# Layer norms of a decoder block: the inverse deviation moves from ScalarE and VectorE to GpSimd

## The diff under test

A tile `power` is filled with -0.5. GpSimd waits for the statistics, adds eps to the variance and raises the sum to that power; ScalarE's two instructions and four of VectorE's five go. VectorE keeps the instruction that makes the shift from mean and inverse deviation. In both attention stages GpSimd does its part right behind the bias addition of the step, and VectorE's one instruction stands where the first of the five stood. The core of the diff, for the cross-attention (the first attention has the same, with the diff's own places) and the last stage:

```diff
             def step(st):
                 for pair in range(H // 2):
...
-                    if pair == 1:
-                        tail(spread, st)
...
-            def refine(st, n):
...
+            def center(st):
+
+                dve.wait_ge(rstd_ready, st.s + 1)
+                if st.since(2):
+                    dve.wait_ge(xn_ready, st.s - 1)
+                nc.vector.scalar_tensor_tensor(shift[:, st.par], mv[:, st.par, :, 0], -1.0, rstd[:, st.par],
+                                               ALU.mult, ALU.mult).then_inc(shift_ready, 1)
...
                     due = [(8, tail, statistics, st), (9, tail, collect, st),
-                           (11, tail, refine, st, 0), (12, tail, refine, st, 1), (13, tail, refine, st, 2),
-                           (14, tail, refine, st, 3), (14, tail, refine, st, 4),
+                           (11, tail, center, st),
...
+            def scales(st):
+
+                pool.wait_ge(stats_ready, st.s + 1)
+                if st.since(2):
+                    pool.wait_ge(xn_ready, st.s - 1)
+                alone(pool)
+                chain.link(nc.gpsimd.tensor_scalar(rstd[:, st.par], mv[:, st.par, :, 1], EPS, None, ALU.add))
+                nc.gpsimd.tensor_tensor(rstd[:, st.par], rstd[:, st.par], power[:], ALU.pow).then_inc(rstd_ready, 1)
+
...
             def step(st):
                 add_bias(st)
+                tail(scales, st)
                 if st.before(B - 1):
                     split_maxima(Step(st.s + 1, 1 - st.par, st.half + st.par, st.low + 1, st.high + 1))
                 tail(scatter if cross else low, st)
...
             for i in range(ROUNDS):
-                spread(i)
-                if i >= 1:
-                    norm(i - 1)
-            norm(ROUNDS - 1)
+                norm(i)
...
             for i in range(ROUNDS):
                 statistics(i)
                 if i >= 1:
-                    refine(i - 1)
-            refine(ROUNDS - 1)
+                    center(i - 1)
+            center(ROUNDS - 1)
+
+        @block.gpsimd
+        def _(pool):
+            chain = Chain(pool, pool_seq)
+            chain.link(nc.gpsimd.memset(power[:], -0.5))
+            for i in range(ROUNDS):
+                pool.wait_ge(stats_ready, i + 1)
+                chain.link(nc.gpsimd.tensor_scalar(rstd[:, part(i)], mv[:, part(i), 1], EPS, None, ALU.add))
+                nc.gpsimd.tensor_tensor(rstd[:, part(i)], rstd[:, part(i)], power[:], ALU.pow).then_inc(rstd_ready, 1)
```

More of the change, by code:

```diff
@@ L195, in first_attention @@
         mv = sb("mv", [P, 2, TT, 2])
-        lnv = sb("lnv", [P, 2, TT])
+        power = sb("power", [P, TT])
         rstd = sb("rstd", [P, 2, TT])
-        newton = sb("newton", [P, 2, TT])
         shift = sb("shift", [P, 2, TT])
@@ L671, in drain_v @@
                 nc.scalar.copy(vo[:].rearrange("p t n -> p (t n)"), m0[:]).then_inc(v2_drained, 1)
[L673 to L677, removed]
             def norm(st):
@@ L685, in norm @@
                     last = nc.scalar.activation(xn[:, st.par, t], total[:, t], ACT.Identity,
-                                                bias=shift[:, st.par, t:t + 1], scale=newton[:, st.par, t:t + 1])
+                                                bias=shift[:, st.par, t:t + 1], scale=rstd[:, st.par, t:t + 1])
                 last.then_inc(xn_ready, 1)
@@ L720, in step @@
                         tail(drain_v, st)
-            steps(act, step, back=4, chain=chain, per_pair=2)
+            steps(act, step, back=4)
             last = batch(B - 1)
-            spread(last)
             norm(last)
@@ L861, in step @@
                        (4, ahead, own_rest, st, 2, 0), (6, ahead, own_rest, st, 2, 1),
-                       (6, tail, refine, st, 0), (7, tail, refine, st, 1), (8, tail, refine, st, 2),
-                       (8, tail, refine, st, 3), (8, tail, refine, st, 4),
+                       (6, tail, center, st),
                        (10, turn_out, st, 0), (11, invert, st, 0), (12, divide, st, 0),
@@ L875, in step @@
                     what(*args)
-            steps(dve, step, back=4, chain=chain, per_pair=2 * (8 + 1 + 4))
+            steps(dve, step, back=4, chain=chain, per_pair=2 * (8 + 1))
             last = batch(B - 1)
@@ L881, in _ @@
             collect(last)
-            for n in range(5):
-                refine(last, n)
+            center(last)
             low_x(last)
@@ L957, in step @@
                     tail(low, st, b)
-            steps(pool, step, back=4, chain=chain, per_pair=2 * (2 + 3 + 3 + 2))
+            steps(pool, step, back=4, chain=chain, per_pair=2 * (2 + 3 + 3 + 2 + 1))
+            scales(batch(B - 1))
             for b in range(2):
@@ L1487, in gates @@
                 nc.scalar.activation(egap[:], gap[:], ACT.Exp).then_inc(egap_ready, 1)
[L1489 to L1493, removed]
             def norm(st):
@@ L1527, in step @@
                     drain_maxima(Step(st.s + 1, 1 - st.par, st.half + st.par, st.low + 1, st.high + 1))
-            steps(act, step, chain=chain, per_pair=2)
+            steps(act, step)
             last = Step(B - 1, 1, B // 2 - 1, B - 1, B - 1)
-            spread(last)
             norm(last)
@@ L1785, in step @@
                     what(*args)
-            steps(dve, step, chain=chain, per_pair=2 * (8 + 1 + 4 + (4 + 3 + 4 if cross else 0)))
+            steps(dve, step, chain=chain, per_pair=2 * (8 + 1 + (4 + 3 + 4 if cross else 0)))
             last = Step(B - 1, 1, B // 2 - 1, B - 1, B - 1)
@@ L1862, in step @@
                 tail(scatter if cross else low, st)
-            steps(pool, step, chain=chain, per_pair=8 if cross else 10)
+            steps(pool, step, chain=chain, per_pair=10 if cross else 12)
             last = Step(B - 1, 1, B // 2 - 1, B - 1, B - 1)
             if cross:
+                scales(last)
                 scatter(last)
@@ L2157, in finish @@
         mv = sb("mv", [P, NTOK, 2])
-        lnv = sb("lnv", [P, NTOK])
+        power = sb("power", [P, GROUP])
         rstd = sb("rstd", [P, NTOK])
-        newton = sb("newton", [P, NTOK])
         shift = sb("shift", [P, NTOK])
-        eps = sb("eps", [P, 1])
-        eps_set = sem("eps_set")
         loaded = [sem(f"loaded{i}") for i in range(ROUNDS)]
@@ L2166, in finish @@
         out_ready, stored = sem("out_ready"), sem("stored")
-        dve_seq, act_seq = sem("dve_seq"), sem("act_seq")
+        dve_seq, pool_seq = sem("dve_seq"), sem("pool_seq")
         block = ctx.enter_context(nc.Block())
@@ L2186, in _ @@
         def _(act):
-            chain = Chain(act, act_seq)
             nc.scalar.preload_act_table_set("natural_log_exp_and_others")
[L2189 to L2194, removed]
             def norm(i):
@@ L2199, in norm @@
                     last = nc.scalar.activation(out[:, t], x[:, t], ACT.Identity,
-                                                bias=shift[:, t:t + 1], scale=newton[:, t:t + 1])
+                                                bias=shift[:, t:t + 1], scale=rstd[:, t:t + 1])
                 last.then_inc(out_ready, 1)
             for i in range(ROUNDS):
-                spread(i)
-                if i >= 1:
-                    norm(i - 1)
-            norm(ROUNDS - 1)
+                norm(i)
         @block.vector
@@ L2211, in _ @@
             chain = Chain(dve, dve_seq)
-            nc.vector.memset(eps[:], EPS).then_inc(eps_set, 1)
             def statistics(i):
@@ L2221, in statistics, with center @@
                 last.then_inc(stats_ready, 1)
-            def refine(i):
+            def center(i):
                 dve.wait_ge(rstd_ready, i + 1)
[L2226 to L2232, removed]
+                nc.vector.scalar_tensor_tensor(shift[:, part(i)], mv[:, part(i), 0], -1.0, rstd[:, part(i)],
+                                               ALU.mult, ALU.mult).then_inc(shift_ready, 1)
             for i in range(ROUNDS):
```

## What the kernel has to compute

```python
def _layernorm(x, axis=-1, eps=1e-05):
    m = jnp.mean(x, axis=axis, keepdims=True)
    v = jnp.var(x, axis=axis, keepdims=True)
    return (x - m) / jnp.sqrt(v + eps)

x = _layernorm(x + _L0_attn_ref(x, ...), axis=-1)
x = _layernorm(x + _L0_xattn_ref(x, ctx_2048, ...), axis=-1)
x = _layernorm(x + _L0_ffn_ref(x, ...), axis=-1)
```

## The kernel as it stood

| | |
|---|---|
| time, median of 3 runs | 1678.91 us (1676.5 to 1679.1) |
| the profiled execution: time, span | 1682.08 us, 1680.3 us |
| busy TensorE (matmul) | 1487.4 us, 89% |
| busy VectorE | 1099.3 us, 65% |
| busy ScalarE | 824.0 us, 49% |
| busy GpSimd | 902.8 us, 54% |

### One profiled run, no edit

One profiled execution on the slowest core, in us unless ns is written; L12 is line 12 of the kernel. 1 busy time (PEld: TensorE's weight loads), 2 busy tenths in 40 slices (PEclk: granted clock), 3 DMA queues, 4 the chain that ended last, 5 costly groups with the idle time before them and its releaser, 6 DMA issues. The chain is left out here.

```text
span 1680.3 us, 39982 instructions
## 1 busy us (share of the span) xinstructions
PE 1487.4 (89%) x13020; PEld 1216.3 (72%) x13020; DVE 1099.3 (65%) x2623; ACT 824.0 (49%) x1599; POOL 902.8 (54%) x1026
## 2 busy tenths in 40 slices
PE   4699999999779899999998399999999999999990
PEld 3477777777534444454545399999999999999990
DVE  3366676676456778787785566757666675766744
ACT  2244444444325464554555355555555555655545
POOL 4244444434210212122222489898998989889980
PEclk8799999999867999999999699999999999999995
DMA  6256676565913644444541466666756566665545
GB/s 168 67 131 141 137 159 137 135 148 136 201 27 87 185 123 127 113 134 112 131 112 45 155 242 191 232 206 207 231 186 240 187 233 204 210 227 175 188 113 207
DMA packets 190409, 268.30 MB, mean 160 GB/s; under 512 B 36016, under 2 KB 164224, under 8 KB 175360
## 3 DMA queue, kind: packets, MB, share of 16 engines
q1 hardware_dynamic: 174192, 246.23, 49.6%
q0 software_dynamic: 14304, 18.75, 5.4%
q10 hardware_dynamic: 1840, 2.41, 0.5%
HBM read 188.70 MB, written 52.65 MB: 144 GB/s over the span
## 5 line engine op out<-in xcount | busy, mean ns | idle before, releaser
L1550 DVE TENSOR_REDUCE c_nm<-c_sm 128x1 f32<-128x333 f32 x512 | 242.0, 490 | 81.7 <-PE c_sm L1204 78.1
L2126 POOL TENSOR_TENSOR e_wd<-wd_raw,e_wd 128x512 fp32r<-128x512 f32 x156 | 238.1, 1526 | 12.7
L2071 DVE TENSOR_TENSOR e_h<-e_u,e_silu 128x512 f32<-128x512 f32 x156 | 106.3, 681 | 206.1 <-PE e_u L1981 206.0
L1451 ACT ACTIVATE c_pm<-c_st 128x512 f32<-128x512 f32 x256 | 139.7, 598 | 197.6 <-PE c_st L1226 197.2
L2051 DVE TENSOR_TENSOR gu_lo<-gu_raw,gu_hi 128x1024 fp32r<-128x1024 f32 x156 | 197.9, 1270 | 32.7 <-ACT gu_hi L2009 32.7
L2009 ACT CAST gu_hi<-gu_raw 128x1024 fp32r<-128x1024 f32 x156 | 163.4, 1049 | 78.4 <-PE e_u L1981 52.2
L1994 PE MATMUL e_y<-e_wd,e_h_hi 128*128 128x256 f32 x624 | 178.8, 287 | 0.8 <-POOL e_wd L2126 0.8
L1979 PE MATMUL e_g<-e_x_hi,gu_hi 128*128 128x256 f32 x624 | 175.1, 281 | 3.8 <-DVE e_h L2071 2.3
L2112 POOL DMA_INDIRECT scratch_sum<-e_y,e_home x78 | 155.2, 1989 | 41.4 <-issue 25.3
L1996 PE MATMUL e_y<-e_wd,e_h_lo 128*128 128x256 f32 x624 | 176.2, 282 | 0.0
L1995 PE MATMUL e_y<-e_wd,e_h_hi 128*128 128x256 f32 x624 | 175.7, 282 | 0.0
(11 more groups left out here) (210 smaller groups left out, 4102.9 us busy)
## 6 DMA issues: line engine op xcount, KB each, us to landing
gu_raw<-in_wg SPq DMA_DIRECT2D x39, 1024.0 KB, 6.9
gu_raw<-in_wu SPq DMA_DIRECT2D x39, 1024.0 KB, 9.5
wd_raw<-in_wd SPq DMA_DIRECT2D x39, 1024.0 KB, 4.7
qs<-b_own SPq DMA_DIRECT2D x192, 64.0 KB, 2.5
ks<-b_own SPq DMA_DIRECT2D x192, 64.0 KB, 2.8
e_xs<-scratch_xs SPq DMA_DIRECT2D x39, 260.0 KB, 8.2
ks<-scratch_k SPq DMA_DIRECT2D x32, 249.8 KB, 3.9
scratch_q<-b_planes SPq DMA_DIRECT2D x16, 384.0 KB, 2.9
```

The lines of the kernel that those rows point to most:

```text
L1550: nc.vector.reduce_max(nm[:, st.par, n // TT, n % TT:n % TT + 1], sm_bank[n % sms][:, 0:NK], AX.X, negate=True).then_inc(sm_drained, 1)
L2126: nc.gpsimd.tensor_tensor(wd[:, st.par, cut, 1], wd_raw[:, cut], wd[:, st.par, cut, 0], ALU.subtract).then_inc(wd_split, 1)
```

## Measured

Run time went up by 1.4%.

The changed kernel took 1708.95 us in the median of its runs against 1678.91 us. In some executions of the kernels with the change the experts' stage, whose code is the same, took some 40 to 45 us longer (743.0 us, before 698.1, in the profiled execution of the changed kernel, which took 1750.71 us); without such executions the ratio is 1.0141, 95% interval 1.0113 to 1.0168, which is 1.0141 x 1678.9 - 1678.9 = about 24 us more. That 24 us is explained here; the experts' stage comes back at the end.

A forecast was written before the change was run, and what follows sets the result against it. Three stages with different limits were summed one by one, VectorE then ScalarE pacing the last: 1678.9 - 4 (last stage) - 5 (first attention) + 3 (cross-attention) = 1672.9, so 1673 us, range 1662 to 1686.

The forecast's parts named there:

- way to a slower kernel: Power takes 2 us or more, half reaching TensorE in cross-attention (16 us), last stage plus 5; about 1695 us; slower 0.22.
- The power costs about 0.4 us, 0.8 with addition and gap: GpSimd's part of the norm: power about 0.4 us, an open term; addition, gap and power together 0.8 us.
- Minus 4 us in the last stage: VectorE's round falls to about 2.0 us, ScalarE paces at 2.1; seven rounds gain 0.5 each, first norm 0.5 sooner.
- Minus 5 us in the first attention: TensorE's wait for the normalized tile goes: First attention: idle GpSimd brings the shift over 1 us sooner, so TensorE's 5.3 us wait goes: minus 5 us.
- Plus 3 us in the cross-attention, since VectorE stands for the power: Cross-attention: power starts only behind GpSimd's bias addition, VectorE stands until about 696.5, TensorE waits for maxima: plus 3 us.
- The loss of 0.2 us per batch: Cross-attention: what VectorE's standing for the power was taken to cost each batch, plus 3 us over the stage.

## Looking back

### Why the prediction was wrong

**The outcome and its cause.** The forecast was 1673 us (1662 to 1686), from a sum of -4 us in the last stage, -5 in the first attention and +3 in the cross-attention. Measured was a ratio of 1.0141, some 24 us more. The cause is not in the norm's arithmetic. The change takes instructions out of VectorE's program, and so the cross-attention's loop, 273 instructions that handle two batches in a turn, begins 60 places earlier; from there it reaches into a fourth block of 128 instructions (a block is what one fetch packet of 8192 bytes brings), and is fetched again in each of its turns. VectorE stops for about 4.8 and 2.1 us at each of four jumps back (27.4 us in all), TensorE stops with it, and the cross-attention goes from 480.1 to 507.9 us. This was shown in both directions. The changed kernel with 64 idle one-column fills of an unused tile at the start of VectorE's program, which only move the loop, had no stops and a cross-attention of 475.9 us; where its experts' stage kept its length (more of that under what stays open) it took 0.9951 of the time before (0.9916 to 0.9985). The kernel before with 68 such fills, and nothing of the change, had the same stops and took 1.0189 (1.0144 to 1.0235). From 0.9951 to 1.0141, and from 1 to 1.0189: the stops cost about 32 us in either kernel, and the changed one lost 24 us because its norm gained 8.

**The step that failed.** The prediction summed work and waits stage by stage and had no term for the instruction stream. It took for granted that what is left of a program costs the same wherever it lies; that term, put at nothing without a reason, was about 32 us. Where the loop came to lie was chance: by the count of places, 273 instructions reach a fourth block from 16 of 128 places. Its way to a slower kernel, a power of 2 us that reaches TensorE and ends at 1695 us, has the right sign by the wrong mechanism: the power took 0.72 us on two columns.

**"The power costs about 0.4 us, 0.8 with addition and gap".** Mis-sized: 0.72 us for two columns and 1.03 for four. With the addition of 0.23 us and the gap it is 1.0 us in the attention stages. No harm from it shows in their batches, as the next points tell.

**"Minus 4 us in the last stage".** Right: 27.5 us became 22.6. VectorE's round fell from 2.63 to 1.84 us (forecast 2.0), GpSimd's 1.3 us hide behind the 1.4 us statistics of the next round, and ScalarE sets the pace as forecast: its 32 normalizations run without a gap, 15.8 us for eight rounds.

**"Minus 5 us in the first attention: TensorE's wait for the normalized tile goes".** The shift did come sooner, and ScalarE's wait for it fell from 13.2 to 7.5 us. TensorE's wait did not go; it went from 5.3 to 6.0 us. Why it stayed, no run shows. The batches still became shorter, from 25.4 to 25.0 us in the settled part of the stage, but those ahead of it vary by more: from the first probability of the first batch to that of the last it took 376.6 and 374.5 us in the two profiled kernels without the change, and 373.4, 373.9, 374.8 and 377.3 us in the four with it (with idle fills and without). So the term lies between -3 and +3 us, and its reason, a wait that ends, was wrong.

**"Plus 3 us in the cross-attention, since VectorE stands for the power".** VectorE does stand, 1.0 us per batch where 0.7 was forecast. But with the fetching out of the way (32 idle fills at the start of VectorE's program) the batches take 26.5 and 26.9 us in turn, to the tenth what they took before. The wait fits into the time that the four dropped instructions free and into VectorE's own waits for TensorE (78.1 us before for the scores, 69.5 with the 32 fills). The loss of 0.2 us per batch was 0.0.

**What it would have come to.** -4.9, something between -3 and +3, and 0 are -2 to -8 us; with the loop back in three blocks the measured gain is 0.0049 x 1679 = 8 us (2.5 to 14), where the experts' stage kept its length. The forecast of -6 comes near this partly by luck: the 5 us of the first attention are not borne out, the 3 us of loss in the cross-attention did not come, and the two errors nearly cancel.

**What stays open.** In some executions of the kernels with the change the experts' stage took about 40 us longer, some 740 us: by their times it was so in 13 of 24, and in none of the 29 executions without the change. So even the change with 64 idle fills is no plain gain: the median of all its eleven executions is 1711.19 us, against 1679.6 us before. The stage has no extra instruction packets in these kernels. In the profile with 64 fills against that with 32, whose stage was short (697.0 us), VectorE's subtraction for `gu_lo` took 1.43 us on average against 1.27, GpSimd's cast of `e_wd` 1.06 against 0.82, and ScalarE waited 70.6 us for the transfers of `gu_raw` against 10.4. What starts the longer stage, and what part the change has in it, no run shows.

### What to carry to other kernels

A long loop in an engine's program has a size and a place, and an edit anywhere ahead of it changes the place. When a kernel gets slower after instructions were taken away, look for idle time at the first instructions of a loop's turn that nothing released, and compare the packets of the instruction queue: 34 became 52 here. If the body nearly fills what the engine keeps, a few idle instructions ahead of it can be worth more than the edit itself: 64 of them at the start of VectorE's program took out the 32 us of the stops, against 8 us that the edit gained. The longer experts' stage, which came with the change in about half of the executions, took back more than that gain.

### What the runs showed of the hardware

The loop of 273 or 289 VectorE instructions ran without a fetch in its later turns where, by the count of places, it lay in three blocks of 128 (the kernel before, and the changed one with 32 and 64 idle fills); where it reached into a fourth (the changed kernel, the same with 128 fills, the kernel before with 68), each turn fetched 5 packets of 8192 bytes, and each jump back cost VectorE a stop of 3.6 to 4.9 us and, at the next block, another of 1.9 to 2.4 us. The batch around it grew by 8.2 to 9.2 us in the changed kernel, more than the 7 us of the stops, with a granted clock of TensorE of 0.79 in the ten us that follow one of them.

The Trainium skill, page "Runtime: NRT & Kernel Launch", section "Instruction fetch mechanics", says that the instruction memory is filled block by block in sequence and that a jump to a target outside the blocks held forces a fetch ahead of execution. This case's traces agree, with the stops of 4.9 and 2.1 us at the jumps back. The same section gives blocks of 256 instructions, two of which are held. By that, moving the loop by 128 places would have to change whether it fits: from place 125, 125 + 273 = 398 lies within two such blocks, and from place 253, 253 + 273 = 526 does not. With 128 idle fills at the start of VectorE's program the stops stayed (19.1 + 8.6 us against 19.0 + 8.4), so on VectorE here the blocks of 128 decide.

GpSimd raised 128x2 values to a power in 0.72 us and 128x4 in 1.03 us, where its addition on the same tiles took 0.23 us.
